# Another order of calls in a half-step of a state-space mixer with routed experts

### What does this kernel compute?

```python
h = layernorm(x) * (1 + ca) + sa
# mixer
zxbcdt = h @ W_in                                   # z 512, xBC 768, dt 8 columns
xBC = silu(conv4(xBC) + conv_b)                     # causal, 4 taps, per channel
for t in tokens:                                    # scan, 8 heads of 64, state 128
    s = s * exp(dt * A) + dt * x[..., None] * B
    y = s @ C
y = (y + D_skip * x) * silu(z)
y = y * rsqrt(mean(y * y) + EPS) * rms_w
y1 = y @ W_out + h
a, gate = split(y1 @ glu_w + glu_b)
y2 = y1 + a * sigmoid(gate)
x = x + ga * (layernorm(y2) * ln_w + ln_b)
# experts
h2 = layernorm(x) * (1 + cb) + sb
scores = sigmoid(h2 @ gate_w.T)
idx = top_k(scores + gate_b, 4)                     # weights scores[idx], normed
out = x + gb * (experts(h2, idx, weights) + shared_expert(h2))
```

### What was edited?

The lists of calls of one half-step get another order on all five queues. No operation is added, dropped or changed, and the semaphores are the same.

```diff
@@ -1183,12 +1183,13 @@
         store(*tail)
     if first and first != (0, 1):
         load_par(*first)
-        for c in range(CH):
-            load_ends(*first, c)
     if second:
         load_again(*second)
     if routed:
         store_h2(*routed)
+    if first and first != (0, 1):
+        for c in range(CH):
+            load_ends(*first, c)

 halves(sp, half)
 def load_raw(r):
@@ -1376,33 +1377,34 @@
     if second:
         project_z(*second, 1)
+    if located:
+        state_add(*tail, 1)
     if tail:
         project_out(*tail)
     if tail and not located:
         state_add(*tail, 1)
     if routed:
         turn_x2(pe, *routed)
-    if second:
-        x_by_token(*second, 0)
     if located:
         positions(pe, *located)
-        state_add(*tail, 1)
-    if second:
-        x_by_token(*second, 1)
+    if second:
         exponents(*second, 0)
+        x_by_token(*second, 0)
     if routed:
         logits(pe, *routed)
     if located:
         turn_rows(pe, 1, STEPS - 2, 0)
-        turn_rows(pe, 0, STEPS - 1, 1)
     if tail:
         glu(*tail)
-    if copied:
-        turn_rows(pe, *copied)
-    if second:
+    if second:
+        x_by_token(*second, 1)
         exponents(*second, 1)
     if first:
         project_xbc(*first, 0)
+    if located:
+        turn_rows(pe, 0, STEPS - 1, 1)
+    if copied:
+        turn_rows(pe, *copied)
     if second:
         b_by_token(*second)
     if tail:
@@ -1415,12 +1417,12 @@
         within(*second, 1)
     if first:
         project_xbc(*first, 1)
+        project_xbc(*first, 2)
+    if second:
+        transpose_y(*second, 0)
     if chosen:
         positions(pe, *chosen)
-    if second:
-        transpose_y(*second, 0)
     if first:
-        project_xbc(*first, 2)
         project_z(*first, 0)
     if second:
         transpose_y(*second, 1)
@@ -1534,10 +1536,6 @@
     last.then_inc(tanh_done[b], 1)

-    if soon:
-        split_h(*soon)
-    if second:
-        silu_z(*second, 1)
     if routed:
         normalize(act, *routed)
     if second:
@@ -1547,24 +1545,27 @@
     if routed:
         modulate(act, *routed)
     if second:
+        silu_z(*second, 1)
+    if soon:
+        split_h(*soon)
+    if second:
         silu_xbc(*second, 2)
-        decays(*second, 0)
     if located:
         copy_rows(act, 1, STEPS - 2, 0)
+    if second:
+        decays(*second, 0)
     if routed:
         score_tanh(act, *routed)
     if tail:
         halve_and_tanh(*tail)
     if second:
         decays(*second, 1)
+        copy_b(*second)
     if first:
         start_conv(*first, 0)
+        copy_xbc(*first, 0)
     if located:
         copy_rows(act, 0, STEPS - 1, 1)
-    if second:
-        copy_b(*second)
-    if first:
-        copy_xbc(*first, 0)
     if copied:
         copy_rows(act, *copied)
     if second:
@@ -1574,19 +1575,19 @@
         start_conv(*first, 1)
     if second:
         squares(*second, 1)
-        split_yT(*second, 0)
     if first:
         copy_xbc(*first, 1)
     if second:
+        split_yT(*second, 0)
         norm_y(*second, 1)
     if first:
-        copy_xbc(*first, 2)
         start_conv(*first, 2)
     if second:
         split_yT(*second, 1)
     if first:
+        silu_z(*first, 0)
+        copy_xbc(*first, 2)
         silu_xbc(*first, 0)
-        silu_z(*first, 0)

 halves(act, half)
 def high(r):
@@ -1764,106 +1765,113 @@
     dve.tensor_scalar(rs[b][:, :], mv[b][:, :, 1], EPS, None, ALU.add).then_inc(ln3[b], 1)

+    if chosen:
+        scores(dve, *chosen)
+    if placed:
+        keep_places(dve, *placed)
     if routed:
         shift_of_norm3(dve, *routed)
     if second:
         conv(*second, 2, 0)
+    if chosen:
+        bias_scores(dve, *chosen)
+    if tail:
+        add_h(*tail)
     if located:
         read_positions(dve, *located)
-    if tail:
-        add_h(*tail)
     if second:
         conv(*second, 2, 1)
     if placed:
-        keep_places(dve, *placed)
-    if chosen:
-        scores(dve, *chosen)
+        top_places(dve, *placed)
     if second:
         conv(*second, 2, 2)
-    if chosen:
-        bias_scores(dve, *chosen)
     if placed:
-        top_places(dve, *placed)
-    if tail:
-        new_state(*tail, 1)
+        same_places(dve, *placed)
     if chosen:
         top_scores(dve, *chosen)
         keep_best(dve, *chosen)
+    if tail:
+        new_state(*tail, 1)
+    if placed:
+        place_scores(dve, *placed)
+    if second:
+        times_end(*second, 0)
+    if chosen:
         strike_best(dve, *chosen)
-        make_mask(dve, *chosen)
+    if second:
+        times_dt(*second, 0)
     if placed:
-        same_places(dve, *placed)
-    if second:
-        times_dt(*second, 0)
-        times_end(*second, 0)
+        place_rows(dve, *placed)
     if located:
         assign(dve, *located)
     if chosen:
+        make_mask(dve, *chosen)
         keep_scores(dve, *chosen)
     if second:
-        times_dt(*second, 1)
-    if placed:
-        place_scores(dve, *placed)
-        place_rows(dve, *placed)
+        times_end(*second, 1)
     if tail:
         gate(*tail)
         add_gated(*tail)
     if second:
-        times_end(*second, 1)
+        times_dt(*second, 1)
         keep_earlier(*second)
+    if chosen:
+        sum_scores(dve, *chosen)
+    if second:
+        times_decay(*second, 0)
+    if picked:
+        choose(dve, *picked)
     if tail:
         norm2_stats(*tail)
     if second:
-        times_decay(*second, 0)
         scale_from_state(*second, 0)
     if tail:
         norm2_aggr(*tail)
     if second:
         new_state(*second, 0)
+    if placed:
+        all_placed(dve, *placed)
+    if chosen:
+        invert_sums(dve, *chosen)
     if tail:
         norm2_guard(*tail)
-    if chosen:
-        sum_scores(dve, *chosen)
     if second:
         times_decay(*second, 1)
         add_within(*second, 0)
-    if placed:
-        all_placed(dve, *placed)
+    if chosen:
+        scale_scores(dve, *chosen)
     if tail:
         center2(*tail)
+    if second:
+        scale_from_state(*second, 1)
+    if tail:
         apply2(*tail)
     if second:
-        scale_from_state(*second, 1)
         mean_square(*second, 0)
-        add_within(*second, 1)
     if first:
         conv(*first, 0, 0)
-    if chosen:
-        invert_sums(dve, *chosen)
-        scale_scores(dve, *chosen)
+    if second:
+        add_within(*second, 1)
+    if tail:
+        norm3_stats(*tail)
+        norm3_aggr(*tail)
     if first:
         conv(*first, 0, 1)
-    if picked:
-        choose(dve, *picked)
     if second:
         mean_square(*second, 1)
     if first:
         conv(*first, 0, 2)
         conv(*first, 1, 0)
     if tail:
-        norm3_stats(*tail)
-    if chosen:
-        read_positions(dve, *chosen)
-    if second:
-        split_yT(*second, 0)
-    if tail:
-        norm3_aggr(*tail)
-    if second:
-        split_yT(*second, 1)
-    if tail:
         norm3_guard(*tail)
     if first:
         conv(*first, 1, 1)
+    if second:
+        split_yT(*second, 0)
+        split_yT(*second, 1)
+    if chosen:
+        read_positions(dve, *chosen)
+    if first:
         conv(*first, 1, 2)

 halves(dve, half)
@@ -1973,25 +1981,23 @@
     if located:
         scatter(pool, 0, STEPS - 2, 0, slice(2, 6))
     if tail:
+        shift_x(*tail)
         decay_state(*tail, 1)
     if sent:
         scatter(pool, *sent, slice(0, 1))
+    if located:
+        scatter(pool, 0, STEPS - 2, 0, slice(6, 8))
     if tail:
         split_y1(*tail)
     if sent:
         scatter(pool, *sent, slice(1, 2))
     if located:
-        scatter(pool, 0, STEPS - 2, 0, slice(6, 8))
-    if tail:
-        shift_x(*tail)
-    if located:
         scatter(pool, 1, STEPS - 2, 0, slice(0, 3))
+    if sent:
+        scatter(pool, *sent, slice(2, 3))
     if soon:
         split_h(*soon)
-    if tail:
-        after_new_state(*tail)
     if sent:
-        scatter(pool, *sent, slice(2, 3))
         scatter(pool, *sent, slice(3, 4))
         scatter(pool, *sent, slice(4, 5))
     if second:
@@ -2000,19 +2006,21 @@
         scatter(pool, *sent, slice(5, 6))
     if tail:
         root_norm2(*tail)
+    if second:
+        gate_y(*second, 0)
     if sent:
         scatter(pool, *sent, slice(6, 7))
     if second:
-        gate_y(*second, 0)
+        root_y(*second, 0)
+        gate_y(*second, 1)
     if sent:
         scatter(pool, *sent, slice(7, 8))
-    if second:
-        root_y(*second, 0)
     if late:
         scatter(pool, *late, slice(0, 2))
     if second:
-        gate_y(*second, 1)
         root_y(*second, 1)
+    if tail:
+        after_new_state(*tail)

 halves(pool, half)
 scatter(pool, 1, N - 2, 0, slice(3, 5))
```

### What did one profiled run look like?

How to read it: one execution, slowest core, us unless ns; L and a number is a source line. 1 busy time by engine, 2 the same in 40 slices (tenths; PEclk the granted TensorE clock), 3 DMA queues, 4 the chain that set the end, 5 groups by cost and what they waited for, 6 DMA issues and landing times. The chain is left out here.

```text
span 1901.8 us, 35726 instructions
## 1 busy us (share of the span) xinstructions
PE 1550.4 (82%) x10562; PEld 1321.7 (69%) x10562; DVE 1423.9 (75%) x3336; ACT 1092.2 (57%) x2311; POOL 1042.6 (55%) x940
## 2 busy tenths in 40 slices
PE   6749999988888988989898894178888887875798
PEld 4337788777777777777777774067777777775565
DVE  6747899999999999999999995434444444442688
ACT  4635766767767676767676764245555545453222
POOL 2113446566666666666666666725555555554553
PEclk9879999999999999999999996589999999997899
DMA  8620011212121212122121215555555555552998
GB/s 283 211 80 32 25 49 43 79 60 79 62 80 61 80 59 72 64 71 71 61 77 62 75 56 171 187 168 157 168 155 159 154 171 149 162 152 75 373 400 322
DMA packets 149368, 238.24 MB, mean 125 GB/s; under 512 B 27792, under 2 KB 96144, under 8 KB 149008
## 3 DMA queue, kind: packets, MB, share of 16 engines
q1 hardware_dynamic: 123296, 166.20, 27.7%
q0 software_dynamic: 25344, 69.50, 9.9%
q10 hardware_dynamic: 544, 0.26, 0.0%
HBM read 128.66 MB, written 109.35 MB: 125 GB/s over the span
## 5 line engine op out<-in xcount | busy, mean ns | idle before, releaser
L2270 POOL DMA_INDIRECT ys_dram<-byo,bids x272 | 261.7, 962 | 256.3 <-DVE bids L2250 155.1
L1625 DVE SCALAR_TENSOR_TENSOR cv<-xc,convw,cv 128x256 f32<-128x256 f32 x576 | 331.0, 629 | 14.1 <-ACT xc L1476 14.1
L1105 POOL DMA_INDIRECT xs_dram<-rows,dest x256 | 264.5, 1033 | 61.5 <-issue 59.2
L2223 DVE TENSOR_TENSOR bhl<-bank,bhh 128x512 fp32r<-128x512 f32 x136 | 94.1, 692 | 195.9 <-ACT bhh L2175 185.0
L116 PE MATMUL bank<-wh,bhh 128*128 x544 | 161.0, 296 | 77.3 <-ACT bhh L2175 63.6
L2175 ACT ACTIVATE bhh<-bank 128x512 fp32r<-128x512 f32 x136 | 83.5, 614 | 185.2 <-PE bank L2108 177.3
L116 PEld LDWEIGHTS bank<-wh,bhh 128*128 128x128 f32 x544 | 103.0, 189 | 90.7 <-issue 90.7
L117 PE MATMUL bank<-wl,bhh 128*128 x544 | 154.9, 285 | 1.5 <-issue 1.5
L118 PE MATMUL bank<-wh,bhl 128*128 x544 | 154.0, 283 | 0.9 <-issue 0.9
L1945 POOL TENSOR_TENSOR state<-state,par 128x512 f32<-128x512 f32 x64 | 94.7, 1479 | 104.5 <-PE bank L1326 104.4
L116 PE MATMUL bank<-hTh,win_hi 128*128 128x256 f32 x384 | 114.5, 298 | 32.1 <-DVE xr L1745 21.4
(11 more groups left out here) (269 smaller groups left out, 5400.0 us busy)
## 6 DMA issues: line engine op xcount, KB each, us to landing
bx<-xs_dram SPq DMA_DIRECT2D x272, 129.0 KB
cy<-ys_dram SPq DMA_DIRECT2D x32, 1024.0 KB, 13.1
px<-in_x SPq DMA_DIRECT2D x16, 512.0 KB, 6.0
h_t<-phT SPq DMA_DIRECT2D x16, 512.0 KB, 3.7
hT<-h_t SPq DMA_DIRECT2D x32, 256.0 KB
xr<-in_x SPq DMA_DIRECT2D x32, 256.0 KB
x_dram<-xr SPq DMA_DIRECT2D x32, 256.0 KB
h_dram<-h SPq DMA_DIRECT2D x32, 256.0 KB
```

What stands on the lines that cost most here:

```text
L1105: pool.indirect_dma_start(out=xs_dram[:, :], out_offset=bass.IndirectOffsetOnAxis(ap=dest[p][:, CH * b + c, k:k + 1], axis=0), in_=rows[b] ...
L1625: dve.scalar_tensor_tensor(cv[b][:, m, :], xc[b][:, m, tap:tap + GROUP], convw[:, m, tap:tap + 1], cv[b][:, m, :], ALU.mult, ALU.add).then ...
L2223: dve.tensor_tensor(hl[u % 2][:, :, :, :].rearrange("p k n t -> p (k n t)"), XT[u % 2][:, :], hh[u % 2][:, :, :, :].rearrange("p k n t -> ...
L2270: pool.indirect_dma_start(out=ys_dram[:, :], out_offset=bass.IndirectOffsetOnAxis(ap=ids[u % XBUF][:, n:n + 1], axis=0), in_=yo[u % YBUF][ ...
```

### What were the times without the change?

| | before |
|---|---|
| time, median of 3 | 1903.9 us (1902.3 to 1906.38) |
| time of the profiled execution | 1903.56 us |
| span in the profile | 1901.8 us |
| busy: TensorE (PE), VectorE (DVE), ScalarE (ACT), GpSimd (POOL) | 1550.4, 1423.9, 1092.2, 1042.6 us |

### What did the forecast say?

VectorE, busy 678 of 700 us, was taken to bound the kernel. Per half-step, 3.8 us less new waits left 2.4, cut to about 1.3; over 32 half-steps 42 us, so 1862 us, range 1818 to 1912 us.

### What happened to the run time?

Run time went down by 3.9%.

| | before | after |
|---|---|---|
| time, median | 1903.1 us | 1826.72 us (1823.62 to 1838.04) |
| ratio to before | | 0.9611, interval 0.9565 to 0.9656 |
| time of the profiled execution | 1903.56 us | 1823.62 us |
| span | 1901.8 us | 1821.5 us |
| busy: TensorE, VectorE, ScalarE, GpSimd | 1550.4, 1423.9, 1092.2, 1042.6 us | 1557.5, 1305.8, 1095.4, 1019.1 us |

A forecast was written before the change was run, and what follows sets the result against it.

The forecast's parts named there:

- VectorE bounds the kernel: In the steady stretch of the mixer VectorE is busy 678 of 700 us, TensorE 627 and GpSimd 461.
- the blocked operations would come free: Per half-step, two multiply-adds into xr can lose 1.5 us, and the alternating copy or comparison about 2.3 us: 3.8 us.
- the taps of the convolution would give nothing: 18 conv taps per half-step lose 3.6 us now; no gain counted, since y1l and gate_y still meet conv pairs.
- The new waits of VectorE: Per half-step, 0.9 us between second split_yT and add_h, and some 0.5 us on the chain from add_within, against 3.8 us.
- The 0.5 us put on the chain from the sums of y through squares and root: The chain from add_within through squares and root is hidden less, costing some 0.5 us per half-step.
- The step that failed is the last one: TensorE has 3.3 us of slack per half-step and waits in order, so 2.4 us becomes about 1.3 us per half-step.
- the sum ahead of the cut: Per half-step, 3.8 us of contention given back, less the new waits, leaves 2.4 us.
- The other side: New order misfits the chain of y; each half-step waits 1 us more than gained, about 1936 us; slower: chance 0.24.

### Why was the prediction right in its mechanism and low in its size?

The measured outcome, 1903.1 to 1826.7 us, has one main cause: VectorE, which paced the half-step, is held up less by GpSimd's elementwise products. A half-step is one pass of every engine through its list. In 24 half-steps with routing VectorE's busy time fell from 31.4 to 27.3 us each, and the half-step from 32.4 to 29.2. With the new order on these two engines alone the kernel took 1833.07 us (ratio 0.9674); with the new order on the other three alone 1884.38 us (0.9942). With every order as before and only one product of GpSimd cut from 1.30 to 0.23 us (it leaves out an addition in 248 of 256 channels), the kernel took 1864.96 us, 29.5 us less than the kernel before beside it (1894.49 us), though GpSimd had a third of its time free. The forecast was 1862 us, within 1818 to 1912; the measured time lies 35 us below it, near the lower end.

- That VectorE bounds the kernel was right: with GpSimd's product cut, the half-step fell by the 1.1 us that VectorE's busy time lost, and with one of three products of a projection left out, some 0.9 us of TensorE per half-step, the kernel before took 1901.73 us (ratio 0.9998).
- That the blocked operations would come free was right in kind. I counted 3.8 us per half-step from the multiply-add into xr, the copy of the best scores and the comparison of places. Measured: 2 x (1170 - 477) ns = 1.39 us and, as copy and comparison alternate, ((2189 - 175) + (2899 - 412)) / 2 ns = 2.25 us, so 3.6 us.
- That the taps of the convolution would give nothing was wrong: 581 to 523 ns of busy time each, times 18, is 1.0 us. (The prediction put what blocking cost them before at 18 x 0.2 = 3.6 us, from a mean of 634 ns, in which taps that overlap count twice; by busy time, 230.0 us for 396, it is 18 x 0.15 = 2.6 us. No term of its sum rests on this.) Not foreseen either: two small operations on the routing tables now meet a product, the mask (420 to 790 ns) and the destinations (175 to 716 ns), 0.46 us per half-step. In all, VectorE's busy time fell by 4.1 us per half-step.
- The new waits of VectorE were sized at 1.4 us. VectorE's idle time rose by 0.9 us per half-step, from 1.0 to 1.9, above all by waits for the output projection ahead of the addition of h (13.3 us in 700, or 0.6 us each), where I had put 0.9 us, and for the gate (7.0 us); these two had cost nothing before. The 0.5 us put on the chain from the sums of y through squares and root showed in no longer wait for the split of y, which fell from 9.3 to 6.7 us.
- The step that failed is the last one: I cut the remaining 2.4 to 1.3 us per half-step, since TensorE had little slack and waits in order. No row stood behind the cut. In steady half-steps with routing 32.4 us became 29.2, so 3.2 us were kept, 4.1 of contention less 0.9 of waits, and the end came 76 us earlier where I had said 42. That the sum ahead of the cut, 2.4 us in 32 half-steps, or 77 us, comes so near is in part luck: 3.2 us in 24 half-steps gave 77.0 us in the profiled executions, while the few ahead of them gave 3.3 us and the last three half-steps took 5.5 us longer.
- The other side, that the chain of y (its sums on VectorE, GpSimd's product and root, transposes, output projection) would then cost more than the contention gave back, had the right chain and the wrong size. After the change TensorE's waits lie on that chain: with the same product of the projection left out the changed kernel took 1824.42 us (ratio 0.9585 against 0.9611), no clear gain, as its matmuls then waited for the normed and split y. VectorE is still busy 27.3 of the 29.2 us, and whether its list or another link of the chain sets the pace stays open. And the half-steps ahead of any routing, which took 29.6 us before, take 28.9: the routing, which had cost about 2.8 us per half-step, now costs some 0.4 us.

One pairing shows the size of a single place: with GpSimd's product put back over the multiply-add into xr and nothing else undone, two of these took 2.05 instead of 0.87 us and the kernel 1850.69 us, 31 us of the gain by the ratios. VectorE's idle time in a half-step stayed at 1.9 us, so the 1.25 us by which the half-step grew are VectorE's busy time.

The Trainium skill, "SBUF — State Buffer", section "SBUF: two separate sides", says that VectorE and GpSimd share a port pair that is locked for a whole instruction, that an operation of VectorE in a two-port mode needs it, and one with two SBUF inputs against a GpSimd operation that reads SBUF, and that whichever starts first gets the pair while the other is blocked fully. This case's trace agrees on the blocking: a comparison that takes 0.41 us beside a scatter took 2.90 us and ended 0.28 us behind the second of two products in a row, while products of 128x512 that read PSUM kept their 0.68 us in either kernel. It does not agree on who wins: the comparison's record starts at 739.40 us, 0.07 us ahead of the first product's (739.47 us), and it still waited for both.

### What carries over to other kernels?

Where VectorE is full, look for operations whose mean is a multiple of the shortest of the same shape, and see in the timeline of both engines whether a GpSimd product lies over them. If so, the product can cost the kernel its own length even if GpSimd idles, as here, where cutting one by 1.07 us took 1.1 us off each half-step. Try VectorE's SBUF-only work beside scatters, whose mean rose here from 1004 to 1057 ns, and its PSUM work beside products. Don't discount such a gain by the next engine's busy share alone, but look for the chain that takes over.

### What did the runs show of the hardware that was not expected?

A tiny operation pays the full price: the copy of 16 columns took 2189 ns on the mean, nearly always beside two products in a row, and takes 175 ns on the mean beside a scatter or nothing. Near 707 us it took 2.39 us, what was left of the two products and 0.04 us more.

Not every operation of GpSimd blocks: beside the root of the norm, a TENSOR_TENSOR on 128x2 that takes 0.87 us, two taps kept their 0.88 us (715.62 us in the trace after).

The blocking goes both ways. GpSimd's product with the state takes 1.04 us, and 1.97 us where VectorE's SBUF-only product began just ahead of it; its mean fell from 1513 to 1095 ns. The timeline of both engines before:

```profile
715.37 1.21 DVE L1652 SCALAR_TENSOR_TENSOR dec<-dec,bg 128x1024 f32<-128x1024 f32 x1
```

```profile
715.51 1.97 POOL L1945 TENSOR_TENSOR state<-state,par 128x512 f32<-128x512 f32 x1 [2.52 <-PE bank L1326]
```

and after, where the same product of VectorE (702.62 to 703.85 us) was all but over:

```profile
703.80 1.04 POOL L1953 TENSOR_TENSOR state<-state,par 128x512 f32<-128x512 f32 x1 [2.85 <-PE bank L1327]
```

TensorE was busy 687 of 700 us at a granted clock of 1.00 (its 2.4 GHz level), and still the work of one projection did not set the pace: with a product left out its busy time fell by 0.8 us in a half-step of 29.2 us, and the ratio moved from 0.9611 to 0.9585, within the intervals.
